# Attention and routing chunks with fewer VectorE operations: maxima split in place, value copies on GpSimd, one-hots and routed rows by broadcast

**Profile.** One profiled execution on the slowest core, in us unless ns is written; L12 is line 12 of the kernel. 1 busy time (PEld: TensorE's weight loads), 2 busy tenths in 40 slices (PEclk: granted clock), 3 DMA queues, 4 the chain that ended last, 5 costly groups with the idle time before them and its releaser, 6 DMA issues. The chain is left out here.

```text
span 413.6 us, 15802 instructions
## 1 busy us (share of the span) xinstructions
PE 350.5 (85%) x5603; PEld 300.9 (73%) x5603; DVE 273.4 (66%) x1161; ACT 211.3 (51%) x574; POOL 211.5 (51%) x336
## 2 busy tenths in 40 slices
PE   0797796999999999999999951599999999999920
PEld 0265585888788777777787830499999999999820
DVE  4565654579899799999999756245555555555515
ACT  0366564566655666566556620165555555555410
POOL 5254544147655576676665554012566665566510
PEclk9999999899999999999999975599999999999985
DMA  7745997989877995453432000222333333333028
GB/s 200 188 119 89 166 248 137 153 136 155 182 178 182 179 147 129 103 130 75 79 83 63 19 23 29 70 67 98 139 119 117 121 120 131 124 117 117 18 62 245
DMA packets 91968, 50.19 MB, mean 121 GB/s; under 512 B 56874, under 2 KB 86220, under 8 KB 91890
## 3 DMA queue, kind: packets, MB, share of 16 engines
q1 hardware_dynamic: 88898, 44.45, 46.1%
q0 software_dynamic: 2272, 4.46, 3.5%
q10 hardware_dynamic: 720, 0.26, 0.3%
HBM read 29.50 MB, written 11.98 MB: 100 GB/s over the span
## 5 line engine op out<-in xcount | busy, mean ns | idle before, releaser
L1303 POOL TENSOR_SCALAR_AFFINE_SELECT amat<-amat 128x512 f32<-128x512 f32 x64 | 41.4, 646 | 74.3 <-ACT amat L819 73.6
L1333 POOL DMA_INDIRECT results<-qas,mrowid x39 | 38.2, 979 | 68.8 <-ACT qas L886 68.8
L832 ACT ACTIVATE pmat<-ps 128x512 f32<-128x512 f32 x64 | 38.4, 600 | 51.6 <-PE ps L641 51.4
L1111 DVE TENSOR_REDUCE mrow<-ps 128x4 f32<-128x512 f32 x64 | 43.8, 684 | 21.5 <-PE ps L588 21.2
L1186 DVE SCALAR_TENSOR_TENSOR qas<-ps,bcol,qas 128x128 f32<-128x128 f32 x78 | 26.4, 350 | 35.1 <-ACT qas L892 22.9
L874 ACT ACTIVATE qas<-ps,bcol 128x128 f32<-128x128 f32 x78 | 24.4, 363 | 39.1 <-PE ps L719 39.1
L1196 DVE SCALAR_TENSOR_TENSOR qas<-ps,bcol,qas 128x128 f32<-128x128 f32 x78 | 23.8, 346 | 28.3 <-ACT qas L874 21.0
L1264 POOL DMA_INDIRECT routed<-routed_row,slot x32 | 32.6, 1017 | 14.2 <-issue 5.8
L819 ACT ACTIVATE amat<-ps 128x512 f32<-128x512 f32 x64 | 38.5, 602 | 2.2 <-PE ps L600 1.7
L641 PE MATMUL ps<-identb,mneg 128*128 128x128 bf16 x512 | 39.6, 220 | 0.0
L1258 POOL TENSOR_TENSOR phik<-u_tok 128x128 f32<-128x128 f32 (+3 forms) x112 | 33.4, 328 | 3.1 <-DVE u_tok L938 3.1
(11 more groups left out here) (172 smaller groups left out, 885.8 us busy)
## 6 DMA issues: line engine op xcount, KB each, us to landing
kv_tok<-w SPq DMA_DIRECT2D x31, 256.0 KB
qa_parts<-wgl SPq DMA_DIRECT2D x12, 256.0 KB, 3.4
ks<-k_parts SPq DMA_DIRECT2D x32, 96.0 KB
qas<-qa_parts SPq DMA_DIRECT2D x32, 96.0 KB
xin<-routed SPq DMA_DIRECT2D x39, 72.0 KB, 1.9
ks<-k_parts SPq DMA_DIRECT2D x32, 64.0 KB
qas<-qa_parts SPq DMA_DIRECT2D x32, 64.0 KB
w<-in_W SPq DMA_DIRECT2D x2, 1024.0 KB, 8.4
```

The lines of the kernel that those rows point to most:

```text
L832: a_(pmat[:, u % 2].rearrange("p g t -> p (g t)"), ps[:, ST, :], ACT.Exp).then_inc(exp_done, 1)
L1111: v.tensor_reduce(mrow[:], ps[:, SQ, :].rearrange("p (a k) -> p a k", k=CH), AX.X, ALU.max).then_inc(max_done, 1)
L1303: q.affine_select(out=amat[:, u % 2], in_=amat[:, u % 2], compare_op=ALU.is_ge, fill=0.0, base=0, pattern=[[0, 4], [1, CH]], channel_multi ...
L1333: q.indirect_dma_start(results, bass.IndirectOffsetOnAxis(mrowid[:, m:m + 1], 0), yw[:, m, :], None, bounds_check=RESULTS - 1, oob_is_err= ...
```

**Old kernel.**

| what | before |
| --- | --- |
| median of 3 runs (lowest to highest) | 416.97 us (414.12 to 419.22) |
| the profiled execution's own time | 415.31 us |
| its span | 413.6 us |
| TensorE matmul busy | 350.5 us (85%) |
| VectorE busy | 273.4 us (66%), 1161 instructions |
| ScalarE busy | 211.3 us (51%) |
| GpSimd busy | 211.5 us (51%), 336 instructions |
| mean granted TensorE clock | 0.946 of full speed |

**Task.**

```python
# attention, 16 heads of 8
h = rmsnorm(layernorm(x), norm_w)
q, k, v = h @ Wq, h @ Wk, h @ Wv
lin = linear_attention_causal(phi(q @ Wqf), phi(k @ Wkf), v)  # phi: 1, x, products of pairs
win = softmax over the last 64 tokens and the own one of (q k^T / sqrt(8)) @ v
x = x + concatenate([lin, win]) @ Wout
# mixture of 8 experts, 2 of them for each token
gout = layernorm(x) @ Wgate + bgate
topv, topi = top_k(gout, 2);  topw = softmax(topv)
z = (h W1 + b1) * (h W2 + b2);  o = silu(z Wg + bg) * (z Wl + bl);  y = o W3 + b3
x = x + sum over the two experts of topw * y
```

**Patch.** VectorE wrote the maxima as `mneg`, two negated bf16 parts, by two operations. Now it writes `mrow` in fp32; the upper 16 bits of each value, read in place as bf16, are the high part, one subtraction gives the low part, and the minus sign sits in the identity. The two copies of values into `v1` go from VectorE (`key_features`) to GpSimd (new `values`). The subtraction ahead of the router's exponential goes into ScalarE's scale and bias. The one-hots of both choices are made by one operation, and the routed row's weights and token numbers by one multiplication and one addition over broadcast operands, with a constant table `vals` in place of `tokid`.

```diff
+    mhigh = mrow[:].rearrange("p b k -> p (b k)").bitcast(BF16).rearrange("p (b k z) -> p b k z", b=2, z=2)[:, :, :, 1]
...
 def maxima(n, b):
     dve.wait_ge(sq_ready, n + 1)
-    dve.wait_ge(mneg_ready, n)
-    v.tensor_reduce(mrow[:], ps[:, SQ, :]..., AX.X, ALU.max).then_inc(max_done, 1)
+    if n > 1:
+        dve.wait_ge(st_ready, n - 1)
+    v.tensor_reduce(mrow[:, b], ps[:, SQ, :]..., AX.X, ALU.max).then_inc(max_done, 1)
     dve.wait_ge(max_done, n + 1)
-    dve.wait_ge(st_ready, n - 1)
-    v.tensor_scalar(mneg[:, b, 0], mrow[:], -1.0, None, ALU.mult).then_inc(nh_done, 1)
-    dve.wait_ge(nh_done, n + 1)
-    v.scalar_tensor_tensor(out=mneg[:, b, 1], in0=mrow[:], scalar=-1.0, in1=mneg[:, b, 0], op0=ALU.mult, op1=ALU.subtract).then_inc(mneg_ready, 1)
+    v.tensor_tensor(mlow[:, b], mrow[:, b], mhigh[:, b], ALU.subtract).then_inc(mlow_ready, 1)
...
 # TensorE, in each unit
-    for part in range(2):
-        t = mm(ps[:, ST, ...], mneg[:, u % 2, part, pr:pr + 1].to_broadcast([128, 128]), identb[:], ...)
+    for part in (mhigh, mlow):
+        t = mm(ps[:, ST, ...], part[:, u % 2, pr:pr + 1].to_broadcast([128, 128]), minus_ident[:], ...)
...
 # VectorE, key_features, once in a chunk
-    for w in range(2):
-        t = v.tensor_copy(values16(v1[:, p, w], 0, HD), kv_tok[:, c, 2 - w, :]...)
-    t.then_inc(v1_ready, 1)
...
 # GpSimd; called behind the mask of unit 1, and once ahead of the first cross products
+def values(c, p):
+    if c > 1:
+        pool.wait_ge(out_ready, UNITS * (c - 1))
+    if c < 2:
+        pool.wait_ge(kv_even, (NC if c else GC) // 2)
+        pool.wait_ge(kv_odd, (NC if c else GC) // 2)
+    for w in range(2):
+        t = q.tensor_copy(values16(v1[:, p, w], 0, HD), kv_tok[:, c, 2 - w, :]...)
+    t.then_inc(v1_ready, 1)
...
 # ScalarE
-    a_(egap[:], gap[:], ACT.Exp).then_inc(r_egap, 1)
+    a_(egap[:], top[:, 0:1], ACT.Exp, scale=-1.0, bias=top[:, 1:2]).then_inc(r_egap, 1)
...
 # VectorE, weights_row, once in a chunk
     v.tensor_scalar(wsum[:], egap[:], 1.0, None, ALU.add)
-    v.tensor_scalar(tmp8[:, 1], onehot[:, 1], float(N), None, ALU.mult)
-    v.reciprocal(w01[:, 0:1], wsum[:])
-    v.tensor_tensor(w01[:, 1:2], w01[:, 0:1], egap[:], ALU.mult)
-    v.tensor_scalar(tmp8[:, 0], onehot[:, 0], w01[:, 0:1], None, ALU.mult)
-    v.scalar_tensor_tensor(out=row[:, D:D + E], in0=onehot[:, 1], scalar=w01[:, 1:2], in1=tmp8[:, 0], op0=ALU.mult, op1=ALU.add)
-    v.scalar_tensor_tensor(out=row[:, D + E:], in0=member[:], scalar=tokid[:, r:r + 1], in1=tmp8[:, 1], op0=ALU.mult, op1=ALU.add)
+    v.reciprocal(vals[:, r, 0, 0:1], wsum[:])
+    v.tensor_tensor(vals[:, r, 1, 0:1], vals[:, r, 0, 0:1], egap[:], ALU.mult)
+    v.tensor_tensor(parts2[:], onehot[:]....to_broadcast([CH, 2, 2, E]), vals[:, r].to_broadcast([CH, 2, 2, E]), ALU.mult)
+    v.tensor_tensor(routed_row[:, b, D:]..., parts2[:, 0], parts2[:, 1], ALU.add)
...
 # VectorE, post, unit 2
-    v.tensor_tensor(gap[:], top[:, 1:2], top[:, 0:1], ALU.subtract)
...
-    for s in range(2):
-        v.tensor_scalar(onehot[:, s], iota8[:], topf[:, s:s + 1], None, ALU.is_equal)
+    v.tensor_tensor(onehot[:], iota8[:]....to_broadcast([CH, 2, E]), topf[:].to_broadcast([CH, 2, E]), ALU.is_equal)
```

More of the change, by code:

```diff
@@ L81, in constants @@
     c["region0"] = np.tile(np.arange(E, dtype=np.float32) * REGION, (128, 1))
-    c["tokid"] = (np.arange(CH)[:, None] + CH * np.arange(NC)[None]).astype(np.float32)
+    vals = np.zeros((CH, NC, 2, 2), np.float32)
+    vals[:, :, :, 1] = (np.arange(CH)[:, None] + CH * np.arange(NC)[None])[:, :, None] + N * np.arange(TOPK)
+    c["vals"] = vals.reshape(CH, NC * 4)
     pad = np.zeros((CH, ROW), np.float32)
@@ L92, in constants @@
     c["valid"] = valid.reshape(NC, H * CH).astype(bf)
-    c["identb"] = np.eye(128, dtype=np.float32).astype(bf)
+    c["minus_ident"] = (-np.eye(128, dtype=np.float32)).astype(bf)
     return c
@@ L122, in build @@
         ident = sb("ident", [128, 128])
-        identb = sb("identb", [128, 128], BF16)
+        minus_ident = sb("minus_ident", [128, 128], BF16)
         sums = sb("sums", [KR, 2, PR], BF16)
@@ L164, in build @@
         state = sb("state", [PR, 2, 2, CH])
-        mrow = sb("mrow", [128, 4])
-        mneg = sb("mneg", [128, 2, 2, 4], BF16)
+        mrow = sb("mrow", [128, 2, 4])
+        mlow = sb("mlow", [128, 2, 4], BF16)
+        mhigh = mrow[:].rearrange("p b k -> p (b k)").bitcast(BF16).rearrange("p (b k z) -> p b k z", b=2, z=2)[:, :, :, 1]
         phiq = sb("phiq", [PR, 2, 4, CH])
@@ L184, in build @@
         iota8 = sb("iota8", [128, E])
-        tokid = sb("tokid", [CH, NC])
+        vals = sb("vals", [CH, NC, 2, 2])
         before = sb("before", [128, 128], BF16)
@@ L195, in build @@
         member = sb("member", [CH, E], BF16)
-        gap = sb("gap", [CH, 1])
         egap = sb("egap", [CH, 1])
         wsum = sb("wsum", [CH, 1])
-        w01 = sb("w01", [CH, 2])
-        tmp8 = sb("tmp8", [CH, 2, E])
+        parts2 = sb("parts2", [CH, 2, 2, E])
         place = sb("place", [CH, E])
@@ L252, in build @@
         keys0_in, keys1_in, win_in, lin_in = ([sem(f"{n}{p}") for p in range(2)] for n in ("keys0_in", "keys1_in", "win_in", "lin_in"))
-        sq_ready, max_done, nh_done, mneg_ready = sem("sq_ready"), sem("max_done"), sem("nh_done"), sem("mneg_ready")
+        sq_ready, max_done, mlow_ready = sem("sq_ready"), sem("max_done"), sem("mlow_ready")
         a_ready, square_done, amask_ready = sem("a_ready"), sem("square_done"), sem("amask_ready")
@@ L265, in build @@
         y_out = [sem(f"y_out{k}") for k in range(4)]
-        (r_logit, r_top, r_idx, r_idxf, r_oh, r_member, r_gap, r_egap, r_ws, r_w, r_w2, r_tmp, r_row, r_place, r_placed, r_slotf, r_slot,
+        (r_logit, r_top, r_idx, r_idxf, r_oh, r_member, r_egap, r_ws, r_w, r_w2, r_tmp, r_row, r_place, r_placed, r_slotf, r_slot,
          r_count, pos_ready, staged, scattered) = tuple(sem(n) for n in (
-             "r_logit", "r_top", "r_idx", "r_idxf", "r_oh", "r_member", "r_gap", "r_egap", "r_ws", "r_w", "r_w2", "r_tmp", "r_row", "r_place",
+             "r_logit", "r_top", "r_idx", "r_idxf", "r_oh", "r_member", "r_egap", "r_ws", "r_w", "r_w2", "r_tmp", "r_row", "r_place",
              "r_placed", "r_slotf", "r_slot", "r_count", "pos_ready", "staged")) + ([sem("scattered0"), sem("scattered1")],)
@@ L350, in _ @@
                     sp.dma_start(ks[KP:KR, p, w], con["krows"]).then_inc(s_in, 16)
-            for dst, name in ((identb, "identb"), (sums, "sums"), (epslin, "epslin")):
+            for dst, name in ((minus_ident, "minus_ident"), (sums, "sums"), (epslin, "epslin")):
                 sp.dma_start(dst[:].rearrange("r a f -> r (a f)") if name == "sums" else dst[:], con[name]).then_inc(c_in, 16)
             def router_in():
-                for dst, name in ((iota8, "iota8"), (region0, "region0"), (tokid, "tokid"), (before, "before"), (ones, "ones"),
+                for dst, name in ((iota8, "iota8"), (region0, "region0"), (vals[:].rearrange("p c k w -> p (c k w)"), "vals"), (before, "before"), (ones, "ones"),
                                   (padrows, "padrows"), (tiles, "tiles"), (count, "region0")):
@@ L630, in chunk @@
                         t.then_inc(state_turned, 1)
-                    pe.wait_ge(mneg_ready, n + 1)
+                    pe.wait_ge(mlow_ready, n + 1)
                     if n:
@@ L639, in chunk @@
                     for pr in range(4):
-                        for part in range(2):
-                            t = mm(ps[:, ST, pr * CH:(pr + 1) * CH], mneg[:, u % 2, part, pr:pr + 1].to_broadcast([128, 128]), identb[:],
-                                   start=False, stop=(part == 1), skip_group_check=True)
+                        for part in (mhigh, mlow):
+                            t = mm(ps[:, ST, pr * CH:(pr + 1) * CH], part[:, u % 2, pr:pr + 1].to_broadcast([128, 128]), minus_ident[:],
+                                   start=False, stop=part is mlow, skip_group_check=True)
                     t.then_inc(st_ready, 1)
@@ L794, in gap_exp @@
             def gap_exp(r):
-                act.wait_ge(r_gap, r + 1)
-                a_(egap[:], gap[:], ACT.Exp).then_inc(r_egap, 1)
+                act.wait_ge(r_top, r + 1)
+                a_(egap[:], top[:, 0:1], ACT.Exp, scale=-1.0, bias=top[:, 1:2]).then_inc(r_egap, 1)
             def post(c, u):
@@ L928, in key_features @@
                 later, kf = folded(c)
-                if c > 1:
-                    dve.wait_ge(out_ready, UNITS * (c - 1))
                 if c < 2:
@@ L939, in key_features @@
                                   kv_tok[:, c, 0, :].rearrange("p (a r g d) -> p a r g d", a=2, r=2, g=4)).then_inc(us, 1)
-                for w in range(2):
-                    t = v.tensor_copy(values16(v1[:, p, w], 0, HD), kv_tok[:, c, 2 - w, :].rearrange("p (a r g d) -> p a r g d", a=2, r=2, g=4))
-                t.then_inc(v1_ready, 1)
                 if later:
@@ L998, in weights_row @@
```

(44 more changed lines are left out.)

**After the run.** The edit saved 1.3% of the run time.

The changed kernel took 410.12 us in the median of 6 runs (409.27 to 413.08), the kernel before 414.47 us in 6 runs: ratio 0.987, 95% interval 0.982 to 0.991. A second comparison, with 23 runs of the kernel before, gave 0.984 (0.980 to 0.989). By the ratios the change saves about 1.3 to 1.6%, 5.5 to 6.5 us; by the medians it saves 4.4 us here and 5.1 us in the second comparison.

What follows compares the result with a forecast made beforehand. The prediction took nearly gapless TensorE to bound the chunk stage. From 416.97 us it subtracted 5.2 us for TensorE's waits and 1.3 us behind the last chunk, giving 410.5 us, range 404.5 to 415.5 us.

Steps and rivals of the forecast that it cites:

- The gain is mostly off the path.: Chunk stage: about 2.0 us less VectorE work per chunk gains little directly, because TensorE is nearly gapless.
- Two waits of 4.5 us in 120 us: TensorE's weight loads at L559 (normalized rows, 2.8 us) and L629 (updated x, 1.7 us); 7.0 us in 187 us.
- three quarters of them back: Chunk stage: of the 7.0 us that TensorE's two waits hold in 187 us, 5.2 us is regained.
- Behind the last chunk 1.3 us: Router's chain, run twice with nothing to hide it: fewer operations save about 0.7 us each time.
- pricing each removed operation at its own duration: VectorE in each chunk: removed copies, one-hot, router operations and subtraction, at profiled or estimated durations, total about 2.0 us.
- The feared side: GpSimd's added copies delay masking and cross products and slow VectorE: 0.6 us in 15 chunks, 426 us; over 2% slower: 0.05.

**Why the prediction was right, and where its reasons were not.**

- **Main cause.** The kernel is about 1.3% faster (410.12 us, ratio 0.987, interval 0.982 to 0.991) because VectorE's operations between TensorE's results and TensorE's next needs got short enough to close TensorE's waits: the wait for the normalized rows fell from 2.8 to 0.2 us in 120 us, and a steady chunk from 11.92 us to TensorE's own 11.37 us. The time of 410.5 us was forecast, within 404.5 to 415.5 us.
- **That it came so close is partly luck.** The forecast took 6.5 us off 416.97 us, the median of three executions of the kernel before. Six executions beside the changed kernel had a median of 414.47 us, and the saving measured was 4.4 us by the medians and 5.5 us by the ratio. Two steps that the forecast did not have, the 2.1 us lost ahead of chunk 2 and the 0.8 us won in the expert stage, are variation between executions.
- **"The gain is mostly off the path."** Right. VectorE was busy 21.8 us less, the span fell by 5.3 us. Leaving two more VectorE operations out of the changed kernel left the steady chunk at 11.37 us; leaving out half of the matmuls that add the maxima took it to 10.93 us. TensorE bounds it.
- **Two waits of 4.5 us in 120 us, three quarters of them back, 5.2 us in all.** The three quarters had no reason given. The two waits fell from 2.8 and 1.7 us to 0.2 us and none. From the wait ahead of chunk 2 to the last maxima the time fell from 163.7 to 158.5 us, 5.2 us (3.8 us by a second profile, 159.9 us). The size was right, its build-up less so: a steady chunk gained 0.55 us, more than the 0.44 us that the two waits hold in a chunk, which over the 14 chunks behind chunk 1 would be 7.7 us; the chunks ahead of chunk 9 gained less than that.
- **Behind the last chunk 1.3 us.** The way from the last division to the expert table fell from 18.2 to 16.8 us, 1.4 us. It varies between profiles: 17.3 to 18.2 us in the five with the router's old operations, 16.4 to 17.4 us in the nine with the new ones, 0.9 us between the means. The term was right in kind and somewhat large.
- **A step that failed: pricing each removed operation at its own duration.** The forecast took 2.0 us a chunk off VectorE; it was busy 21.8 us less in all, about 1.4 us for each of 16 chunks. The one-hot for both choices takes 438 ns, not the 267 ns of one. And part of what VectorE lost was not its work, but time in which operations were held beside GpSimd's mask and scatter. A subtraction of 128 x 4 numbers took 0.16 us alone and 0.61 us when it began 0.04 us behind a mask. The operation that makes the normalized rows, which the diff doesn't touch, fell from 887 to 662 ns in the mean. Shown by cutting only the masks: the kernel before, with two masks of each chunk at 0.25 instead of 0.65 us, went from 11.92 to 11.47 us a chunk and to a ratio of 0.988, with all its VectorE operations.
- **So the parts don't add up.** With only the maxima put back the kernel took 415.59 us, with only the router's operations 415.40 us, beside 411.44 us for the changed kernel in that comparison: each alone costs most of the gain. The router's return shifted the maxima's subtraction into a mask, TensorE then waited 0.5 us in a chunk for the running count, and the chunk was 11.92 us again. With that variant's masks short it was 11.37 us. The prediction had the router count mainly behind the last chunk.
- **The feared side.** GpSimd's two added value copies were feared to cost up to 0.6 us a chunk. Nothing of it can be seen, nor a gain: with them back on VectorE the kernel took 409.63 us and a steady chunk 11.37 us. They do hold VectorE a little (one small product of the router takes 0.50 us with them on GpSimd and 0.24 us without), and the steady chunk stays the same.
- **Not foreseen:** TensorE's wait ahead of chunk 2, which in the profiles ends between 70 and 75 us whatever the variant, swallows what the first chunks win. Issuing those loads earlier cut it to 2.2 us, and the time came back as waits in chunks 3 to 5. What exactly sets the pace of those loads stays open.

**What to carry to other kernels.**

Where a bound engine shows small waits on a second engine, sum these waits: they are a first estimate of what relieving the second one gives (here 0.44 us in a chunk, where 0.55 us came). The rest of its busy time was worth nothing here. Before an operation of VectorE is priced, look at what GpSimd runs beside it: moving it out from behind a long GpSimd operation, or cutting that one, can be worth as much as removing it. Gains of such parts are not additive, so undo them one by one before crediting any; here one of three was worth nothing and each of the other two, put back alone, cost most of the gain.

**What the hardware showed beyond what was expected.**

- A VectorE operation of 0.16 us (two SBUF inputs, 4 elements per partition) takes 0.61 us beside GpSimd's 0.64 us mask, and a normalization of 0.34 us takes 1.01 us, or 1.47 us when a scatter, a mask and two copies follow each other on GpSimd. GpSimd's own operations kept their durations (641 to 646 ns for the mask).
- Such a hold came in steps here: with the same instructions in each chunk, the normalization took 0.65 and 1.47 us in turn, and the chunks 11.58 and 12.17 us.
- Near the start of the program a pair of 128 x 256 matmuls of the key and value projection took 1.06 us until about 24 us in the profile of the kernel before, and 0.60 us from 19.6 us on in that of the changed one, while the granted clock reads 1.00 from 16 to 24 us in both. Why is not shown. The chunks then began 1.9 us apart (49.4 and 47.5 us), which the wait ahead of chunk 2 absorbed.
